# One attention kernel: q from three float32r products per chunk, and the first two x pairs bounded together with q

**Profile.** The page is one execution under the profiler, slowest core; times in us unless marked ns, Lnnn a source line. Parts: engine busy times, 40 slices in busy tenths (PEclk is TensorE's granted clock), DMA queues, the critical chain, the costliest instruction groups (busy, mean ns, idle before and its releaser), DMA issues.

```text
span 158.8 us, 2767 instructions; the slowest of 8 cores (156.9 to 158.8 us)
## 1 busy us (share of the span) xinstructions
PE 150.2 (95%) x1047; PEld 107.2 (68%) x1047; DVE 136.7 (86%) x231; ACT 108.1 (68%) x129; POOL 73.0 (46%) x51
## 2 busy tenths in 40 slices
PE   7799999999999999999999999999999999999950
PEld 7699755355555555589999989899855555564430
DVE  1796999899989998889969999999999999962871
ACT  3440544959999999999949688988698692121041
POOL 1461699554335977787550554399000006600121
PEclk9999999999999999999999999999999999999996
DMA  5999999999999833423540878430021000000014
GB/s 131 266 318 286 366 321 332 310 332 346 318 355 277 264 115 109 120 99 101 151 149 0 210 157 294 159 96 36 4 83 50 0 0 0 0 4 0 0 66 149
DMA packets 8075, 25.30 MB, mean 159 GB/s; under 512 B 896, under 2 KB 1024, under 8 KB 7936
## 3 DMA queue, kind: packets, MB, share of 16 engines
q1 hardware_dynamic: 8016, 25.11, 50.8%
q10 hardware_dynamic: 48, 0.03, 0.1%
HBM read 24.29 MB, written 0.85 MB: 158 GB/s over the span
## 4 chain that ended last, share of the span: by engine, by line
PE 79%; DVE 11%; issue 4%; DMA 3%; ACT 1%; POOLq 0%; POOL 0%
PE ps L999 11%; PE ps L996 11%; PE ps L995 11%; PE ps L1032 9%; PE ps L1034 9%; PE ps L1033 9%; PE ps L969 7%; PE ps L1111 5%; DMA S<-fq 3%; PE ps L942 3%; DVE S L745 2%; PE ps L950 2%; PE ps L951 2%; DVE S L739 2%; DVE ps L712 1%
## 5 line engine op out<-in xcount | busy, mean ns | idle before, releaser
L1032 PE MATMUL ps<-S,V 128*128 128x208 f16 (+1 forms) x152 | 43.3, 285 | 0.4 <-DVE S L745 0.4
L1034 PE MATMUL ps<-S,V 128*128 128x208 f16 (+1 forms) x152 | 43.2, 284 | 0.0
L1033 PE MATMUL ps<-S,V 128*128 128x208 f16 (+1 forms) x152 | 43.2, 284 | 0.0
L999 PE MATMUL ps<-qs,xs 128*128 128x416 f16 (+1 forms) x136 | 40.6, 299 | 0.1
L995 PE MATMUL ps<-qs,xs 128*128 128x416 f16 (+1 forms) x136 | 40.6, 298 | 0.1
L996 PE MATMUL ps<-qs,xs 128*128 128x416 f16 (+1 forms) x136 | 40.6, 298 | 0.0
L379 POOL TENSOR_TENSOR xs<-V,xs 128x1024 f16<-128x1024 f32 x13 | 27.7, 2136 | 17.0 <-ACT xs L420 17.0
L384 POOL TENSOR_TENSOR V<-v,V 128x1024 f16<-128x1024 f32 x8 | 17.3, 2166 | 16.9 <-ACT V L438 16.9
L417 ACT ACTIVATE V<-V,sc 128x1024 f32<-128x1024 f32 x13 | 14.8, 1141 | 7.5 <-DVE sc L580 7.5
L1032 PEld LDWEIGHTS ps<-S,V 128*128 128x128 f16 x152 | 14.9, 98 | 5.9 <-DVE S L745 1.5
L1034 PEld LDWEIGHTS ps<-S,V 128*128 128x128 f16 x152 | 14.9, 98 | 4.4
(11 more groups left out here) (104 smaller groups left out, 258.4 us busy)
## 6 DMA issues: line engine op xcount, KB each, us to landing
v<-x_nat SPq DMA_DIRECT2D x13, 512.0 KB, 5.2
adj_t<-adjT SPq DMA_DIRECT2D x13, 416.0 KB, 7.9
V<-xT SPq DMA_DIRECT2D x7, 512.0 KB, 15.0
V<-xT SPq DMA_DIRECT2D x3, 1024.0 KB, 20.5
S<-fq SPq DMA_DIRECT2D x4, 465.0 KB, 5.9
S<-WgT SPq DMA_DIRECT2D x4, 256.0 KB, 10.3
W_n<-W SPq DMA_DIRECT2D x1, 1024.0 KB, 20.3
xs<-x_rows SPq DMA_DIRECT2D x3, 256.0 KB, 3.9
```

The lines of the kernel that those rows point to most:

```text
L999: last = nc.tensor.matmul(dst[:, j, :], x_hi, q_rest, start=False, stop=(k == KC - 1))
L1032: nc.tensor.matmul(dst, x_hi, w_hi, start=(t == 0 and lo == 0), stop=False)
L1033: nc.tensor.matmul(dst, x_hi, w_lo, start=False, stop=False)
L1034: last = nc.tensor.matmul(dst, x_lo, w_hi, start=False, stop=(t == T - 1))
```

**Old kernel.**

- time, median of 3 runs: 160.99 us (160.58 to 161.05)
- the profiled execution: its own time: 160.57 us
- its span on the slowest core: 158.8 us (the cores: 156.9 to 158.8)
- TensorE (PE) busy: 150.2 us, 95%
- VectorE (DVE) busy: 136.7 us, 86%
- ScalarE (ACT) busy: 108.1 us, 68%
- GpSimd (POOL) busy: 73.0 us, 46%
- chain that ended last: PE 79%, DVE 11%, issue 4%, DMA 3%, ACT 1%

**Computes.**

```python
f = x @ Wf + bf
g = x @ Wg + bg
e = relu(f @ g.T)
scores = where(adj > 0, e, -9e15)
attention = softmax(scores, axis=1)
out = layernorm(x + attention @ (x @ W + bW))
```

**Modification.**

- f: chunk 0 is multiplied as plain fp32 (4 matmuls) straight from the loaded input; chunks 1 to 3 keep the three float32r products. The two matmuls that filled a gap are gone, and one more is issued at the start.
- q: ScalarE rounds Wg (`wg_r`) and f (`f_r`) to float32r and GpSimd subtracts for the low parts; TensorE does 48 float32r matmuls in place of 16 fp32 ones. ScalarE now reads each block of f from PSUM twice, once for `f_r` and once for `f32`.
- The product of f with -bg moves from GpSimd to ScalarE. One of GpSimd's two additions of its parts moves behind the low half of x pair 0.
- The bounds of x pairs 0 and 1 and of q are joined in one step of five transposes, the later joins move back by a unit, and the VectorE maxima of x pieces 5, 6 and 7 move behind the evacuations of score units 0 and 1.
- All four Wg chunks are loaded ahead of the first x piece.

The renumbering of scale columns, the semaphores, and the buffer `f_r` (shaped as `wg_r`, 416 columns wide) are left out of the diff.

```diff
--- before
+++ after
@@ -52,20 +52,18 @@
     XPIECES = [(0, 2), (2, 4), (4, 6), (6, 8), (8, 10), (10, 12), (12, 14), (14, 18), (18, 22), (22, T)]
-    XGROUPS = [(0, 1), (1, 3), (3, 6), (6, len(XPIECES))]
+    XGROUPS = [(0, 2), (2, 4), (4, 6), (6, len(XPIECES))]
     NX, NG = len(XPIECES), len(XGROUPS)
     ACT_PIECES = 8
     GROUP_PAIRS = [XPIECES[b - 1][1] // 2 for _, b in XGROUPS]
-    X_JOINS, Q_JOIN, W_JOIN = (0, 2, 3, 4), 1, 5
-    JOIN_WIDTH = (1, 4, 1, 1, 1, 1)
-    NJ = len(JOIN_WIDTH)
+    X_JOINS, W_JOIN, NJ = (0, 1, 2, 3), 4, 5
     ADJ_RING, SIGN_RING, V_RING, E_RING, SLOTS = 4, 3, 4, 6, 3
     END_GROUPS = (4, 2, 2)
     END_TILES = sum(END_GROUPS)
     START_TILES = 12
     TAIL_TILES = 4
-    WARM_UP, FILL = 8, 2
+    WARM_UP = 9
     DENSE = (0.73105858, -1.37795275)
@@ -92,8 +90,10 @@
-        with nc.sbuf_tensor("fq_r", [P, 2, KC, NQ + D], F32R) as rounded:
+        with nc.sbuf_tensor("fq_r", [P, 2, KC - 1, NQ + D], F32R) as rounded:
             fq_r = rounded
+            with nc.sbuf_tensor("wg_r", [P, 2, KC, D], F32R) as rounded:
+                wg_r = rounded
         xs = sb("xs", [P, T, 2, D], F16)
...
@@ -234,7 +240,8 @@
-        JOIN_BANKS = (2, 3, 1, 1, slot_bank(5), slot_bank(FULL))
+        JOIN_PARTS = ([(2, 0, 1), (3, 1, 5)], [(1, 0, 1)], [(slot_bank(3), 0, 1)], [(slot_bank(5), 0, 1)],
+                      [(slot_bank(FULL), 0, 1)])
@@ -303,12 +310,9 @@
-            load_wg(0)
-            load_wg(1)
-            load_x(0)
-            load_wg(2)
-            load_wg(3)
-            for n in range(1, 6):
+            for k in range(KC):
+                load_wg(k)
+            for n in range(6):
                 load_x(n)
@@ -358,26 +362,31 @@
+            for k in range(1, KC):
+                pool.wait_ge(fq_hi, k)
+                nc.gpsimd.tensor_tensor(Wf_r[:, 1, k - 1, :], Wf_s[:, k, :], fq_hi32[:, k - 1, NQ:NQ + D],
+                                        ALU.subtract).then_inc(Wf_lo, 1)
+
             for k in range(KC):
-                pool.wait_ge(fq_hi, k + 1)
-                nc.gpsimd.tensor_tensor(Wf_r[:, 1, k, :], Wf_s[:, k, :], fq_hi32[:, k, NQ:NQ + D],
-                                        ALU.subtract).then_inc(Wf_lo, 1)
-
-            pool.wait_ge(nbg_ready, 1)
-            for k in range(KC):
-                pool.wait_ge(f_ready, k + 1)
-                nc.gpsimd.tensor_scalar(fbg[:, k, :], f32[:, k, :], neg_bg[:, k:k + 1], None,
-                                        ALU.mult).then_inc(fbg_parts, 1)
+                pool.wait_ge(wg_hi, k + 1)
+                nc.gpsimd.tensor_tensor(wg_r[:, 1, k, :], WgT_s[:, k, :], wg_hi32[:, k, :],
+                                        ALU.subtract).then_inc(wg_lo, 1)
+            for m in range(KC):
+                pool.wait_ge(f_hi, m + 1)
+                pool.wait_ge(f_ready, m + 1)
+                nc.gpsimd.tensor_tensor(f_r[:, 1, m, :], f32[:, m, :], f_hi32[:, m, :],
+                                        ALU.subtract).then_inc(f_lo, 1)
             pool.wait_ge(fbg_parts, KC)
             nc.gpsimd.tensor_tensor(fbg[:, 0:2, :], fbg[:, 0:2, :], fbg[:, 2:4, :], ALU.add).then_inc(fbg_parts, 1)
-            pool.wait_ge(fbg_parts, KC + 1)
-            nc.gpsimd.tensor_tensor(fbg[:, 0, :], fbg[:, 0, :], fbg[:, 1, :], ALU.add).then_inc(fbg_ready, 1)
             for pair in range(NPAIR):
                 pool.wait_ge(xs_hi, pair + 1)
                 tiles = slice(2 * pair, 2 * pair + 2)
                 nc.gpsimd.tensor_tensor(xs[:, tiles, 1, :], x_all[:, tiles, :], xs[:, tiles, 0, :],
                                         ALU.subtract).then_inc(xs_lo, 1)
+                if pair == 0:
+                    pool.wait_ge(fbg_parts, KC + 1)
+                    nc.gpsimd.tensor_tensor(fbg[:, 0, :], fbg[:, 0, :], fbg[:, 1, :], ALU.add).then_inc(fbg_ready, 1)
             for pair in range(V_EARLY):
@@ -470,23 +479,32 @@
+            for k in range(1, KC):
+                act.wait_ge(f_in[k], 16)
+                nc.scalar.copy(fq_r[:, 0, k - 1, :], fq_s[:, k, 0:NQ + D]).then_inc(fq_hi, 1)
             for k in range(KC):
-                act.wait_ge(f_in[k], 16)
-                nc.scalar.copy(fq_r[:, 0, k, :], fq_s[:, k, 0:NQ + D]).then_inc(fq_hi, 1)
-            for m in range(KC):
-                act.wait_ge(f_done, m + 1)
-                nc.scalar.activation(f32[:, m, :], ps[:, F_BANK + m, 0:NQ], ACT.Identity,
-                                     bias=bf_c[:, m:m + 1]).then_inc(f_ready, 1)
+                act.wait_ge(wg_in[k], 16)
+                nc.scalar.copy(wg_r[:, 0, k, :], WgT_s[:, k, :]).then_inc(wg_hi, 1)
+            act.wait_ge(f_in[0], 16)
+            for out_f, ready in ((f_r[:, 0, :, :], f_hi), (f32, f_ready)):
+                for m in range(KC):
+                    act.wait_ge(f_done, m + 1)
+                    nc.scalar.activation(out_f[:, m, :], ps[:, F_BANK + m, 0:NQ], ACT.Identity,
+                                         bias=bf_c[:, m:m + 1]).then_inc(ready, 1)
+            act.wait_ge(nbg_ready, 1)
+            for k in range(KC):
+                act.wait_ge(f_ready, k + 1)
+                nc.scalar.activation(fbg[:, k, :], f32[:, k, :], ACT.Copy, scale=neg_bg[:, k:k + 1]).then_inc(fbg_parts, 1)
             x_split(0)
             x_split(1)
             act.wait_ge(q_scaled, 1)
             for m in range(KC):
                 act.wait_ge(q_done, m + 1)
                 nc.scalar.activation(qs[:, 0, m, :], ps[:, Q_BANK + m, 0:NQ], ACT.Copy, scale=col(sQ)).then_inc(q_hi, 1)
-            x_split(2)
             act.wait_ge(nb_done, 1)
             nc.scalar.copy(nb[:, :], ps[:, NB_BANK, 0:NQ]).then_inc(nb_ready, 1)
             edge_sign(0)
+            x_split(2)
             x_split(3)
@@ -583,10 +601,10 @@
                 dve.wait_ge(peak_laid, n + 1)
-                w = JOIN_WIDTH[n]
-                laid = ps[:, JOIN_BANKS[n], 0:w * P].rearrange("p (w k) -> p w k", w=w)
-                link(nc.vector.tensor_reduce(sc[:, dst:dst + w], laid, AX.X, ALU.max))
-                nc.vector.tensor_scalar(sc[:, dst:dst + w], sc[:, dst:dst + w], LEAST_MAX, None,
+                for bank, a, b in JOIN_PARTS[n]:
+                    laid = ps[:, bank, 0:(b - a) * P].rearrange("p (w k) -> p w k", k=P)
+                    link(nc.vector.tensor_reduce(sc[:, dst + a:dst + b], laid, AX.X, ALU.max))
+                nc.vector.tensor_scalar(sc[:, dst:dst + b], sc[:, dst:dst + b], LEAST_MAX, None,
                                         ALU.max).then_inc(peak_joined, 1)
@@ -646,42 +664,35 @@
                 amax(stat(WF_STAT + k), Wf_s[:, k, :])
-                dve.wait_ge(fq_hi, k + 1)
-                nc.vector.tensor_tensor(xq_r[:, 1, k, :], xq_s[:, k, :], fq_hi32[:, k, 0:NQ],
-                                        ALU.subtract).then_inc(xq_lo, 1)
+                if k:
+                    dve.wait_ge(fq_hi, k)
+                    nc.vector.tensor_tensor(xq_r[:, 1, k - 1, :], xq_s[:, k, :], fq_hi32[:, k - 1, 0:NQ],
+                                            ALU.subtract).then_inc(xq_lo, 1)
             nc.vector.tensor_scalar(neg_bg[:, :], bg_c, -1.0, None, ALU.mult).then_inc(nbg_ready, 1)
-            link(nc.vector.tensor_reduce(peak[:, Q_JOIN, 3:4], bf_c, AX.X, ALU.max, apply_absolute_value=True))
-            wg_max(0)
-            wg_max(1)
-            assert XGROUPS[0] == (0, 1)
-            dve.wait_ge(x_in[0], 16)
-            amax(peak[:, X_JOINS[0], 0:1], x_all[:, XPIECES[0][0]:XPIECES[0][1], :]).then_inc(peak_ready, 1)
-            wg_max(2)
-            link(wg_max(3))
-            nc.vector.tensor_reduce(peak[:, Q_JOIN, 0:3], stats[:, XQ_STAT:W_STAT].rearrange("p (g c) -> p g c", c=KC), AX.X,
-                                    ALU.max).then_inc(peak_ready, 1)
-            x_max(1)
-            link(x_max(2))
-            x_peak(1)
+            link(nc.vector.tensor_reduce(peak[:, 0, 4:5], bf_c, AX.X, ALU.max, apply_absolute_value=True))
+            for k in range(KC - 1):
+                wg_max(k)
+            link(wg_max(KC - 1))
+            link(nc.vector.tensor_reduce(peak[:, 0, 1:4], stats[:, XQ_STAT:W_STAT].rearrange("p (g c) -> p g c", c=KC),
+                                         AX.X, ALU.max))
+            x_max(0)
+            link(x_max(1))
+            x_peak(0)
             x_group(0)
-            take_peak(Q_JOIN, mXq)
             link(nc.vector.tensor_scalar(col(mF), col(mXq), col(mWf), float(D), ALU.mult, ALU.mult))
             link(nc.vector.tensor_scalar(col(mF), col(mF), col(mBf), None, ALU.add))
             link(nc.vector.tensor_scalar(col(mQ), col(mF), col(mWg), float(D), ALU.mult, ALU.mult))
             scale_of(sQ, mQ).then_inc(q_scaled, 1)
             dve.wait_ge(q_scaled, 1)
-            x_group(1)
-            x_max(3)
-            x_max(4)
+            x_max(2)
+            link(x_max(3))
+            x_peak(1)
             for m in range(KC):
                 q_low(m)
-            link(x_max(5))
-            x_peak(2)
```

(111 more changed lines are left out.)

**Estimate beforehand.** It took TensorE as busy nearly throughout, so gains need an earlier score start. Of 2.1 to 3 us saved on TensorE, 1.1 us reaches the scores and moves up whole, the maxima hidden: 160.0 us, range 158.7 to 161.2.

**After the run.** The edit cost 2.5% of the run time.

The changed kernel is slower. Its median is 165.2 us, against 160.79 us for the kernel before, and the ratio is 1.0248 (95% interval 1.0213 to 1.0282), about 4 us. One of the four runs (181.34 us) was in a slower state of the chip, with a lower clock on some cores; it counts in the median, which is 164.9 us without it, and is left out of the ratio. The profiled execution took 164.21 us; its span is 162.3 us on the slowest core, 3.5 us more than the 158.8 us before.

The account below looks back on a forecast made before the run.

Parts of the forecast that it names:

- The three PSUM slots should hide that: Score stage: the moved maxima, about 4 us on VectorE busy 18.83 of 20 us, would be hidden by three PSUM slots.
- The gain on TensorE in the q stage: q on TensorE: 48 passes at 0.19 us, 9.1 us, replace 32 at 0.35 us, 11.2 us; 2.1 us less.
- It begins near 23.0: ScalarE before the scores: scales x pair 0 near 23.0, runs both pairs in 4.4 us, takes q at 27.4.
- 1.1 us reaches the scores: Start of scores: of 2.1 to 3 us saved on TensorE, 1.1 us makes the scores start sooner.
- The way to slower that it named: Start: VectorE and GpSimd slow each other, q and pair 0 come 1 us later, scores await masking; 162.0 us; slower 0.14.
- f's first chunk in fp32: f on TensorE: 12 passes (2.3 us) become 8 (2.8 us or more), starting about 1 us sooner; f ends 0 to 1 us earlier.

**Why the prediction was wrong.**

The prediction said 160.0 us and faster; the change costs 2.5%, 165.2 us. The main cause, and the largest of three, is that VectorE's maxima over later x pieces were moved behind the first score units. VectorE then falls behind, and TensorE, which executes in order, stands about 1.5 us on every core in front of a small transpose that needs VectorE's results. With the maxima put back into VectorE's idle time alone, the kernel took 162.9 us (ratio to the kernel before 1.0136 in place of 1.0248).

- **"The three PSUM slots should hide that" is the step that failed, and it cost most.** It was said of the moved maxima (about 4 us) on a VectorE that is 94% busy in the score stage. The slots do cover late masking, which no score matmul was seen to wait for. They do not cover the join of the fourth group of bounds (the transpose that spreads a bound over all partitions): it stands in TensorE's program behind unit 3, writes into the slot of unit 2 and needs VectorE's peak, which comes behind the evacuation and masking of unit 2. VectorE reached them late, TensorE waited 1.46 us (0.67 for the masking, 0.78 more for the peak), and the score stage grew from 56.5 to 58.8 us. With the maxima early it was 57.3 us and the wait 0.4 us (cores at full clock).
- **The gain on TensorE in the q stage was right, and it turned into a loss.** The 48 float32r matmuls at 0.19 us do take about 2 us less than the 16 fp32 ones, as predicted; q ended 1.5 us sooner. As TensorE was not what the scores waited for, this became idle time, 1.8 to 2.6 us, and behind it three of eight cores were granted half of the clock, 1.2 in place of 2.4 GHz, for about 3.4 us. This was not foreseen at all. Filling the gap with nine small matmuls kept all cores at full clock, and the time was 163.7 us in place of 165.2 (ratio 1.0186, its interval just touching that of the changed kernel). With the maxima early too it was 162.0 us (1.0082). The Trainium skill, TensorE: Matmul & The Clock Gate, section "What's actually happening", says that of the clock "the default state is throttled, and activity releases the throttle"; the trace agrees on those three cores, with 0.54 granted on one of them behind 2.56 us of idleness, while another core idled 2.55 us and kept its clock.
- **"It begins near 23.0" and "1.1 us reaches the scores" were wrong.** The prediction had ScalarE scale x pair 0 near 23.0 and start the scores 1.1 us sooner. On the mean of the cores ScalarE began at 23.9 us (21.2 before) and the scores at 29.0 (28.6 before). The chain is VectorE's: peak, transposes, scale. The prediction's sum asked only whether GpSimd's new work was late itself, and put at nothing that it blocks VectorE (which it named only as a way to slower). On all eight cores the negation of bg's four columns took 1.26 us in place of 0.16 while GpSimd made the low parts of Wg, ahead of the peak, and the operation on the five joined bounds took 0.6 to 1.3 us in place of 0.17. (The kernel before had one such block, of about 1.6 us on five cores and 0.8 us on one, but behind the scale of x pair 0.) Without the float32r parts the peak of x pairs 0 and 1 was ready at 18.8 us on the mean, not 20.6; 1.1 us of that is the block on the negation. The Trainium skill, SBUF — State Buffer, section "SBUF: two separate sides", says that GpSimd and some kinds of VectorE operation take the same pair of ports, which the one that starts first holds for its whole instruction; the trace agrees, since the blocked operations end within 0.04 us of one of GpSimd's.
- **The way to slower that it named was half of what happened.** It was to be VectorE and GpSimd slowing each other, q and pair 0 coming 1 us later, and the scores waiting for masking, 162.0 us. VectorE was slowed and the start lost its gain, but q itself ended sooner, no score matmul waited for masking (only the join did, 0.67 us), and the rest came from the peak at the join and from the clock.
- **f's first chunk in fp32, f times bg on ScalarE and the joined bound were together right as no loss.** With all of these in place, the maxima early, q in fp32 and its join one chunk sooner, the kernel took 161.0 us, a ratio of 1.0014 (0.998 to 1.0048). These three were not measured one by one.

Summed by ratios: the order of the maxima 1.1 points, the idle time and the clock 0.5 to 0.6, and the late start about 0.7 (1.0082 with maxima early and gap filled, 1.0014 with q in fp32 and the first join one chunk sooner, where the scores begin 0.6 us sooner and their stage is 0.3 us shorter); what is left, 0.1, is within the interval. The last of the three is the least sure, and it is not the float32r form of q alone: with q in fp32 and the join in its place behind the second chunk the ratio was 1.0089, no better than 1.0082. The 0.7 came only when the join was moved too, so that TensorE took up the sooner peak. With float32r q that move alone has nothing to give, since TensorE already waits there for the peak (0.2 to 1.0 us, by core); no run tried it.

**What to carry to other kernels.**

Before work is moved behind a stage because buffers cover it, list everything in that stage that waits for the moved engine, small transposes and bounds too, and not only the buffered stream; an engine that executes in order waits for the smallest of them. A saving on an engine that the next stage does not wait for becomes idle time, and on TensorE idle time can cost clock: ask first who releases the next stage. And when fp32 work is split into parts, price the splitting by what it holds up on the neighbouring engine and not only by its own length.

**What was not expected of the hardware.**

- The idle time that lowered the clock was short, and it did so on some cores only. With 1.9 us of idleness cores 3 and 6 fell and cores 0, 4 and 5 did not; with 2.6 us core 2 fell, and with 2.5 us core 7 did not. With the maxima early cores 2, 3 and 4 fell behind 1.8, 2.5 and 1.9 us, and core 6 kept its clock behind 2.8 us. Idle times as short as 1.1 us (q in fp32) cost no core its clock. What decides between the cores stays open here.
- The low clock cost 1.4 to 1.6 us per core that fell: score stages of 60.2 to 60.4 us against 58.8.
- A VectorE operation on a handful of columns can last as long as GpSimd's running instructions: 2.58 us where 0.17 us is its own time. In all eight kernels, every scaling of 4 or 5 columns that took longer than its own time ended 0.01 to 0.04 us behind one of GpSimd's operations. It held for scalings of 4 and 5 columns. Maxima did not lengthen beside GpSimd (four over 512 columns took 2.46 us with and without it), nor did the scaling of a single column, by the same line of the kernel before (0.15 us at 21.51 on its slowest core, with GpSimd at work from 17.09 to 22.31).
